# Products of constant tables on TensorE during three waits for statistics

## What was changed

A helper issues `n` products of 128x128 weights with a 128x512 f16 table into PSUM bank 0, whose content nothing reads at those places. It is called at five places: 10 times after the statistics that precede band mixing, 4 times after those of the quantiser, and in the joint stage 7 times ahead of the statistics, 12 times behind them and 20 times ahead of the convolution.

```diff
+            def keep_clock(n):
+
+                for _ in range(n):
+                    pe.matmul(bank(0), conv_hi[:, 0, :], score_hi[:], start=True, stop=True)
+
             def mean(b, layer):
...
                     pe.wait_ge(s_wb, a * HALVES + HALVES)
                     past(pe)
                     stats(a, 0)
+                    keep_clock(10)
 
             halves_of(0, None)
             barrier(pe, 0, 0)
...
                 stats(b, 2)
 
+                keep_clock(4)
                 pe.wait_ge(s_bias, 2 * b + 2)
                 past(pe)
                 pe.matmul(bank(6), shift_rows, cq[:], start=True, stop=True).then_inc(s_cb, 1)
...
                 barrier(pe, b, 4)
 
 
+                keep_clock(7)
                 stats(b, 3)
 
+                keep_clock(12)
                 pe.wait_ge(s_b2, b * 4 + 2)
                 past(pe)
...
                 t.then_inc(s_b2, 1)
+                keep_clock(20)
                 halves_of(None if last else b + 1, b)
                 barrier(pe, b + 1, 0)
```

## The computation

```python
def _gn(v, G=32, eps=1e-5):
    B_, H_, W_, C_ = v.shape
    g = v.reshape(B_, H_, W_, G, C_ // G)
    m = jnp.mean(g, axis=(1, 2, 4), keepdims=True)
    s = jnp.var(g, axis=(1, 2, 4), keepdims=True)
    return ((g - m) / jnp.sqrt(s + eps)).reshape(v.shape)

x = x + _L0_conv_ref(_gn(x), ...)  # two-level wavelet analysis, mixing of the four bands, synthesis,
                                   # plus a dense product and bias, gelu
x = x + _L1_conv_ref(_gn(x), ...)  # 2-D Fourier transform, 16 x 16 modes mixed, inverse transform
x = x + _L2_conv_ref(_gn(x), codebook)      # quantiser: the nearest of 512 codes for each pixel
x = x + _L3_conv_ref(_gn(x), kernel, bias)  # 3 x 3 convolution, cyclic, and bias
```

## Baseline

| | before |
|---|---|
| time, median of 3 | 8206.11 us (8202.25 to 8210.97) |
| the profiled execution, its time | 8213.84 us |
| the profiled execution, its span | 8212.0 us |
| TensorE busy (matmul) | 7571.7 us, 92% |
| VectorE busy | 7073.5 us, 86% |
| ScalarE busy | 5800.1 us, 71% |
| GpSimd busy | 3275.8 us, 40% |
| mean granted TensorE clock | 0.94 of full speed |

### Its profile

How to read it: one execution, slowest core, us unless ns; L and a number is a source line. 1 busy time by engine, 2 the same in 40 slices (tenths; PEclk the granted TensorE clock), 3 DMA queues, 4 the chain that set the end, 5 groups by cost and what they waited for, 6 DMA issues and landing times. The chain is left out here.

```text
span 8212.0 us, 209758 instructions
## 1 busy us (share of the span) xinstructions
PE 7571.7 (92%) x65648; PEld 3979.8 (48%) x65648; DVE 7073.5 (86%) x15707; ACT 5800.1 (71%) x10034; POOL 3275.8 (40%) x2964
## 2 busy tenths in 40 slices
PE   3889998899999999999999999999999899998999
PEld 2543456434564345633456334563355533565334
DVE  7879898798888988799887998879988799887984
ACT  3679747796478954689547994579945699467972
POOL 5424454244432444334443344424444244542430
PEclk6889999899999999899998999989999899998999
DMA  8100261002610035100451005410053100621002
GB/s 197 55 33 2 48 164 46 23 2 67 170 43 3 2 86 151 43 2 2 103 134 43 2 2 123 115 43 2 2 140 103 38 2 9 154 81 38 1 8 76
DMA packets 1039441, 483.26 MB, mean 59 GB/s; under 512 B 738944, under 2 KB 1004384, under 8 KB 1028192
## 3 DMA queue, kind: packets, MB, share of 16 engines
q1 hardware_dynamic: 1038432, 470.73, 21.7%
HBM read 295.29 MB, written 175.37 MB: 57 GB/s over the span
## 5 line engine op out<-in xcount | busy, mean ns | idle before, releaser
L813 PE MATMUL PS<-score_hi,R 64*128 64x512 f16 x8192 | 1578.0, 383 | 3.3 <-DVE negsharp L1528 3.1
L1095 ACT ACTIVATE SCR<-SCR,negsharp 128x512 fp8e4<-128x512 f32 x2048 | 1330.4, 711 | 0.0
L1095 ACT ACTIVATE SCR<-R,negsharp 128x512 fp8e4<-128x512 f32 x2048 | 1329.4, 710 | 0.1
L1528 DVE CUSTOM_DVE_ANT_0 R<-PS,SCR 128x512 f32<-128x512 f32 x2048 | 1319.6, 685 | 11.2 <-PE PS L813 6.1
L1528 DVE CUSTOM_DVE_ANT_0 SCR<-PS,SCR 128x512 f32<-128x512 f32 x2048 | 1319.6, 685 | 7.6 <-issue 4.5
L1682 POOL TENSOR_TENSOR R<-X,tiny 128x1024 f16<-128x1024 f32 x240 | 454.7, 1894 | 2084.3 <-PE PS L813 2084.3
L946 ACT ACTIVATE R<-PS 128x512 f32<-128x512 f32 x512 | 305.7, 597 | 1235.8 <-PE PS L547 1235.8
L513 PE MATMUL PS<-R,conv_hi 128*128 128x512 f16 x3072 | 1017.2, 385 | 48.6 <-POOL R L1629 48.6
L1159 DVE BATCH_NORM_STATS2 bnst<-X 128x6 f32<-128x512 f32 x1280 | 847.3, 686 | 14.4 <-ACT X L909 6.6
L843 PE MATMUL PS<-R,code_hi 128*64 128x512 fp8e4 x4096 | 827.1, 400 | 11.6 <-DVE X L1535 11.1
L813 PEld LDWEIGHTS PS<-score_hi,R 64*128 64x128 f16 x8192 | 400.7, 94 | 862.0 <-DVE negsharp L1528 415.3
(11 more groups left out here) (205 smaller groups left out, 16633.5 us busy)
## 6 DMA issues: line engine op xcount, KB each, us to landing
SCR<-x SPq DMA_DIRECT2D x450, 352.0 KB, 4.5
out<-R SPq DMA_DIRECT2D x256, 512.0 KB, 3.2
R<-mode_halves SPq DMA_DIRECT2D x48, 1024.0 KB, 4.9
row_bands<-SCR SPq DMA_DIRECT2D x120, 256.0 KB, 4.3
R<-row_bands SPq DMA_DIRECT2D x48, 512.0 KB, 5.4
SCR<-mode_halves SPq DMA_DIRECT2D x16, 1024.0 KB, 5.8
R<-x SPq DMA_DIRECT2D x30, 352.0 KB, 4.6
R<-modes SPq DMA_DIRECT2D x8, 1024.0 KB, 8.2
```

The lines of the kernel that those rows point to most:

```text
L813: t = pe.matmul(bank(2 * (k % 3) + q), left[c % 2][rows, pix], table[rows, :], start=i == 0, stop=i == 2)
L1095: act.activation(OH[k % 3][t2].bitcast(F8), sharp[(2 * k + t2) % 16], ACT.Exp, bias=negsharp[:, k % 8, t2:t2 + 1], scale=-1.0, saturate=Fa ...
L1528: dve.tensor_tensor_reduce(sharp[(2 * k + t2) % 16], bank(2 * (k % 3) + t2), code_bias, -SHARP, FAR, ALU.add, ALU.min, negsharp[:, k % 8, ...
```

## A guess before measuring

TensorE, at about half clock after waits in three places, was taken to hold up the other engines. Gains of 0.65, 1.2 and 1.0 sum to 2.85 us an image, 23 us for eight: 8183 us, 8 in 10 between 8164 and 8204.

## Measured

New time over old: 0.996, so close to no change.

| | before | after |
|---|---|---|
| time, median of 7 each | 8210.89 us (8202.25 to 8215.84) | 8172.95 us (8157.45 to 8185.26) |
| ratio after to before | | 0.996, 95% interval 0.9951 to 0.997 |
| span of the profiled execution | 8212.0 us | 8171.1 us |
| mean granted TensorE clock | 0.94 | 0.96 |

What follows compares the result with a forecast made beforehand.

Steps and rivals of the forecast that it cites:

- joint stage 0.65 us an image: Joint stage: 1.65 us won at the convolution's start less 1.0 us lost on the late mean, 0.65 us an image.
- band mixing 1.2: Band mixing: 10 products fit the 5.52 us wait; transposes and products start at full clock, winning 1.2 us an image.
- quantiser 1.0: Quantiser: 4 products raise the clock perhaps 2 us earlier, winning 1.0 us on bias product and first scores.
- nothing else changes: Outside the three places: no other change, as the bank is unread and the products wait for nothing.
- The convolution's start: Joint stage, 960 to 965 us: 2.9 us ran at half speed; 1.65 us an image to be won.
- the one that took 1.0 us off again: Joint stage: the 7 products need 3.0 us at the low clock, making the mean late by about 1.0 us.
- the overshoot that was feared: Joint stage rival: 20 low-clock products take 8.6 us against 6.09; 8240 us in all; slower by over 0.2% given 0.10.
- the forecast mechanism: Band mixing: filling the wait makes transposes and products start at full clock, worth 1.2 us an image.
- TensorE is what the others wait for in all three places: Joint stage, band mixing, quantiser: the other engines wait for TensorE, so a cycle won there shifts all that follows.

## Looking back

### Why the prediction was right in its total and wrong in its parts

The total was forecast at 8183 us (8164 to 8204), 23 us less than the 8206 known then, and came at 8172.95, 33 us less by the ratio. The direction and size hold. The sum behind it had three terms (joint stage 0.65 us an image, band mixing 1.2, quantiser 1.0), and none of them came as put; "nothing else changes" didn't hold either. That the total came out is luck in this sense: a joint stage worth three times its price and a gain in code without an edit made up for the two other terms.

**Main cause.** The joint stage now starts its convolution at the full TensorE clock. Before, in the first image, the granted clock lay at 0.50 to 0.58 in the wait (945 to 960 us) and at 0.71 from 960 to 965 us, where the convolution begins; after, it is 1.00 from 945 to 965 us. That is worth 2.10 us an image, 16.8 us in all, in the two profiles, about half of what the change won. With the joint stage's products alone the kernel took 8176.28 us, against 8203.59 for the kernel before beside it, the gain of the whole change (0.9961 against 0.996); with the same number of products 8 columns wide the joint stage kept its low clock and its old length (305.18 us against 305.25). The cause of the other half isn't shown.

**The joint stage was priced at 0.65 us an image and gave 2.10.** The convolution's start was sized rightly (1.65 us; 1.78 measured from its first product on). No run shows the 1.65 us as such: in the eight images of the kernel before, the full clock came 2.8 to 5.7 us after the convolution's first product, and the mean of 0.71 between 960 and 965 us gives half of 2.9 us. The step that failed is the one that took 1.0 us off again: that the 7 products ahead of the statistics would run at the low clock, take 3.0 us and make the mean late. They took 1.67 us and ended 0.42 us before the mean's product. The low clock was read from the mean of a stretch, 0.58 from 945 to 950 us, and the 7 stand ahead of the place where it falls. The kernel before shows that already, in the second image, in the two products of the statistics (of the mean, then of the variance):

```profile
1951.96 0.38 PE L552 MATMUL PS<-agg,grp 128*128 128x1 f32 x2 [3.72 <-DVE agg L1292]
...
1952.84 0.59 PE L556 MATMUL PS<-tiny,grp 128*128 128x1 f32 x2 [0.50 <-DVE tiny L1270]
```

Two like products took 0.38 us for the mean and 0.59 for the variance: at 1951.96 the clock was still full, some 2 us behind the place of the 7. What the 7 add is that it doesn't fall afterwards. Leaving them out made the 12 behind the statistics take 5.28 us instead of 2.75. The page "TensorE: Matmul & The Clock Gate" of the Trainium skill, section "What's actually happening", has the gate follow how busy TensorE has been recently, between 1.2 and 2.4 GHz, which this trace bears out at this place. And yet the convolution began at the full clock without the 7 too: it was back behind the 12, and the 20 took 4.49 us. So the overshoot that was feared, 20 products at the low clock against a wait of 6.09 us, didn't come even there.

**Band mixing was priced at 1.2 us an image, and that came in two of eight images.** The step that failed is that the clock would be back, and stay, when the transposes start. In five images it wasn't back, and the transposes still took 1.94 us, the low-clock length. In the seventh the clock came back and fell again after 0.6 us. In the fourth and fifth it held: the eight transposes took 1.07 and 1.06 us, and from the first of them to layer 0's first product it was 37.40 and 37.39 us. In the kernel before, the images lie between 38.36 and 39.81 us, so there the forecast mechanism is at work, at about its forecast size. With band mixing's 10 and the quantiser's 4 alone, the transposes began at the full clock in five of eight images, but in four of these it fell again within 0.6 us, and the whole stretch from band mixing to the mode stage took 183.66 us, exactly as before. In none of the 48 images of the six kernels without the 10 did the transposes begin at the full clock. So the 10 do act on the clock: it is full at the first transpose in eight of the 16 images that have them, and stays so in three. In the kernel with all of the change the whole stretch was 1.36 us shorter, 0.40 with the joint stage's alone; as it was 0.00 with band mixing's alone, most of that can't be put down to the 10.

**The quantiser was priced at 1.0 us an image and gave nothing.** The step that failed has two parts. The clock didn't rise in time for the bias product, which took 2.05 us after 2.04 before (second image; from its start to the first score it is 1.98 us in both kernels, as a mean of eight). And where the first scores did run at the full clock, it won nothing, for they aren't what ends last. In the second image of the kernel before, TensorE's scores wait for VectorE's maxima here (the last line shown):

```profile
1540.25 2.04 PE L798 MATMUL PS<-cq,SCR 128*128 128x512 f32 x2 [2.21 <-DVE SCR L1511]
...
1545.49 0.39 PE L813 MATMUL PS<-score_hi,R 64*128 64x512 f16 x2 [0.71 <-DVE negsharp L1528]
```

From the bias product to the first score that waits it is 1545.49 - 1540.25 = 5.24 us; after the change, with scores that began at the full clock, 1543.34 - 1538.10 = 5.24 us. The wait merely grew from 0.71 to 1.15 us. The claim that TensorE is what the others wait for in all three places was wrong for this one.

**Half of the gain came from where nothing was predicted.** The change won 33 us, of which the joint stage is 17. 12.6 us of the 40.9 us between the profiled spans lie between mode stage and quantiser, and 10.9 in band mixing and layer 0 (5.8 of these ahead of layer 0's first product). In the mode stage TensorE works through stretches of f32 transposes and small products at the low clock, and where in the stage the clock rises differs from image to image in one execution of one kernel. The kernel before, second and third image, TensorE in the mode stage:

```profile
1445.38 1.97 PE L732 MATMUL PS<-dfh,SCR 128*128 128x64 f32 x8
1447.15 1.06 PE L717 MATMUL PS<-id,SCR 128*128 128x128 f32 x4
...
2445.03 1.81 PE L732 MATMUL PS<-dfh,SCR 128*128 128x64 f32 x8
2446.63 1.06 PE L717 MATMUL PS<-id,SCR 128*128 128x128 f32 x4
2447.49 1.10 PE L732 MATMUL PS<-dfh,SCR 128*128 128x64 f32 x8
2448.43 0.65 PE L717 MATMUL PS<-id,SCR 128*128 128x128 f32 x4
```

In the third image the same pair falls from 1.81 and 1.06 us to 1.10 and 0.65 in the middle of the stage, in the second it doesn't; the stage took 45.80 us in the second and 39.57 in the third (to the first product of the inverse transform). The stretches of the two say the same (granted clock third from the right):

```profile
1430.00:1440.00 10.00, 10.00 (x49) 9.94 (x49) 1.56 (x10) 3.87 (x6) 0.00 (x0) 0.50 0.01 2
1440.00:1450.00 10.00, 10.00 (x44) 8.52 (x44) 2.92 (x9) 1.79 (x3) 0.00 (x0) 0.50 0.08 14
...
2440.00:2450.00 10.00, 10.00 (x53) 9.35 (x53) 1.86 (x8) 4.42 (x7) 0.00 (x0) 0.62 0.01 3
2450.00:2460.00 10.00, 7.77 (x161) 7.12 (x160) 5.21 (x16) 1.50 (x4) 0.00 (x0) 0.90 0.74 284
```

Over all eight images the stretch from mode stage to quantiser runs from 102.5 to 112.1 us before, mean 107.21, and 105.64 after. The six experiments' kernels, all changed only elsewhere, have means from 103.10 to 107.74 there. Over the 64 images of the eight profiles, its length goes with its time at the low clock: the correlation is 0.93, and each us at the low clock costs some 0.35 us. The kernel with 39 narrow products is the plainest: it wins nothing in the joint stage, is 16 us faster all the same (8 to 25 by the interval), and its profile has the time in this stretch (104.18 us). So something outside the joint stage was won on average, and not by the chance of one execution, although the profiles overstate its size: that of the kernel before took 8213.84 us, more than each median measured of it (8199.00 to 8210.89). That the clock's level decides how long the stage takes is shown by the rows; that the change shortens it by moving when the stage begins is argued, not shown. Added instructions also move the code behind them, and no run separates that from the shift in time. A plain delay didn't settle it: 1.1 us more in each convolution cost 10 us, about its own length, but 2.1 us more cost 48 us, nearly three times it. The same section of the Trainium skill's page "TensorE: Matmul & The Clock Gate" says that one kernel measures 6, 11 or 14 matmuls at the low clock in different runs; the two images above show a spread of that kind within one run. What stays open is whether the other half of the gain would be kept after any next edit.

### What to carry to other kernels

Keeping TensorE busy through a wait pays only where it is TensorE whose next work ends last, and where the clock is really back by then: look for a granted clock of 1.00 and for the full-speed length of the first real instruction behind the wait, not for a filled gap, and look in every repetition, as here it held in two of eight. Price filler by the clock at the very place where it goes in: the mean of a stretch of 5 us said 0.58 where the products came before the fall, and took 1.67 us for the 3.0 expected. And before a difference of a few tenths of a per cent is put down to an edit, split it by stages: here half of it sat in stages without any edit, and 39 nearly empty products an image moved the time by 0.2%.

### What the runs showed of the hardware

- A TensorE that was busy throughout was still at the low clock: from 1430 to 1450 us of the kernel before it was busy 10.00 of 10 us in both stretches, in f32 transposes and products 64 columns wide, at 0.50.
- After the same 10 products of 512 columns the transposes began at the low clock in five of the changed kernel's eight images (4.43 us for the 10 in the second, with a pause of 1.24 us) and at the full clock in three, in one of which it was low again after 0.6 us. Without the 7 ahead of them, after 12 products in 5.28 us at the low clock it was back by about the start of the 20 behind them.
- In the kernel before the clock fell 0.3 to 3.0 us after the start of the joint stage's aggregate, and came back 2.8 to 5.7 us after the convolution's first product.
- Equal code differs by up to 9.6 us from image to image in one execution (112.1 against 102.5 us from mode stage to quantiser) by where the clock changes.
